# SyncE's transfers of the first batch in an order of their own

## The edit

SyncE no longer runs `body(-1)`. A function `first_batch()` issues the same transfers in another order: the first half's store, the loads of heads 0 to 3, the second half's store, the loads of heads 4 to 7, the loads of heads 8 to 15, the load of x for batch 2, the store of batch 1's first half, batch 0's first maxima rows, and last the loads of batch 1's first half of the stacks. The other engines' programs are unchanged.

```diff
--- before.py
+++ after.py
@@ -368,20 +368,19 @@
                     sp.dma_start(parts_d[n % 2, side, :, half * 8:(half + 1) * 8, :, :].rearrange("s h d t -> (h d) s t"),
                                  parts[:, 2 * side + half, :, :]).then_inc(half_stored[half], 16)
 
+            def load_heads(n, first, heads, done, sides=(0, 1)):
+                hs = slice(first, first + heads)
+                for side in sides:
+                    stack, order = ((q_stack, Q_PARTS), (k_stack, K_PARTS))[side]
+                    for g, part in enumerate(order):
+                        sp.dma_start(stack[DH * g:DH * (g + 1), n % 2, hs, :],
+                                     parts_d[n % 2, side, part, hs].rearrange("h d t -> d h t")).then_inc(done, 16)
+
             def load_stacks(n, half):
 
                 wait(sp, st_full, ST_UNITS * (NG * (n - 2) + 2 * half + 2))
                 sp.wait_ge(half_stored[half], 32 * (n + 1))
-                pieces = [(8 * half, 8, half_loaded[n % 2][half])]
-                if n == 0 and half == 0:
-
-                    pieces = [(0, 4, quarter_loaded), (4, 4, half_loaded[0][0])]
-                for first, heads, done in pieces:
-                    hs = slice(first, first + heads)
-                    for side, stack, order in ((0, q_stack, Q_PARTS), (1, k_stack, K_PARTS)):
-                        for g, part in enumerate(order):
-                            sp.dma_start(stack[DH * g:DH * (g + 1), n % 2, hs, :],
-                                         parts_d[n % 2, side, part, hs].rearrange("h d t -> d h t")).then_inc(done, 16)
+                load_heads(n, 8 * half, 8, half_loaded[n % 2][half])
 
             def load_w2(q):
                 es = slice(2 * q, 2 * q + 2)
@@ -396,6 +395,21 @@
                 for k in range(KD):
                     sp.dma_start(wrout[:, k, :], w_router[:, k * P:(k + 1) * P].rearrange("e p -> p e"), allow_slow_non_contiguous=True).then_inc(w_loaded, 16)
 
+            def first_batch():
+
+                store_parts(0, 0)
+                sp.wait_ge(half_stored[0], 32)
+                load_heads(0, 0, 4, quarter_loaded)
+                store_parts(0, 1)
+                load_heads(0, 4, 4, half_loaded[0][0])
+                sp.wait_ge(half_stored[1], 32)
+                load_heads(0, 8, 8, half_loaded[0][1])
+                sp.wait_ge(mv_full, MV["X1", 0] + 1)
+                load_x(2, 0, x_loaded[0])
+                store_parts(1, 0)
+                load_maxima(0, 0)
+                load_stacks(1, 0)
+
             def body(b):
                 core, post, nxt, ahead, late = flags(b)
                 n = b + 1
@@ -422,9 +436,6 @@
                     load_maxima(b, 1)
                 if nxt:
                     load_stacks(n, 1)
-                if b == -1:
-                    store_parts(1, 0)
-                    load_stacks(1, 0)
                 if post:
 
                     sp.wait_ge(mv_done, MV["J1", b - 1] + 1)
@@ -448,7 +459,8 @@
             sp.wait_ge(consts_made, 1)
             for q in range(2):
                 sp.dma_start(out[TOK + q * P:TOK + (q + 1) * P, :], pad[:, q, 0:D]).then_inc(x1_stored[q], 16)
-            for b in range(-1, B):
+            first_batch()
+            for b in range(B):
                 body(b)
 
             def store_table(which):
```

## What the kernel has to compute

```python
x = x + attn(layernorm(x))          # qkv = y @ c_attn_w + b; softmax(q k^T / 4, causal) @ v; @ c_proj_w + b
x = x + experts(layernorm(x))
# experts: logits = y @ router_w.T; top 2 of 8, softmax over the two
# out = sum over the two: weight * (gelu(y @ w1[e]) @ w2[e])
```

## Where the time went without the edit

| | before |
|---|---|
| time, median of 3 runs | 825.18 us (822.07 to 850.07) |
| the profiled execution's own time | 820.64 us |
| its span | 818.7 us |
| TensorE busy | 722.2 us (88%) |
| VectorE busy | 566.4 us (69%) |
| ScalarE busy | 442.3 us (54%) |
| GpSimd busy | 359.6 us (44%) |
| DMA, mean over the span | 134 GB/s |

### Profiler output for the unedited kernel

How to read it: one execution, slowest core, us unless ns; L and a number is a source line. 1 busy time by engine, 2 the same in 40 slices (tenths; PEclk the granted TensorE clock), 3 DMA queues, 4 the chain that set the end, 5 groups by cost and what they waited for, 6 DMA issues and landing times.

```text
span 818.7 us, 16343 instructions
## 1 busy us (share of the span) xinstructions
PE 722.2 (88%) x5662; PEld 516.8 (63%) x5662; DVE 566.4 (69%) x1539; ACT 442.3 (54%) x767; POOL 359.6 (44%) x524
## 2 busy tenths in 40 slices
PE   4755998999999999999999988889998999999992
PEld 2413554555555555555555544369998899999992
DVE  6753876588788688688687679868675566665651
ACT  3401674465466466465565456555664565665550
POOL 3300443133633533533533525804756564556544
PEclk9955999999999999999999999989999999999997
DMA  5497449719819609808818826416789887877763
GB/s 140 145 167 89 98 53 191 90 30 157 173 41 189 168 8 191 153 33 164 144 38 158 154 50 208 149 53 167 162 195 231 191 167 162 180 165 163 159 132 40
DMA packets 100345, 109.35 MB, mean 134 GB/s; under 512 B 11624, under 2 KB 87913, under 8 KB 100265
## 3 DMA queue, kind: packets, MB, share of 16 engines
q1 hardware_dynamic: 85849, 89.36, 49.5%
q0 software_dynamic: 14416, 18.95, 13.9%
HBM read 69.69 MB, written 38.10 MB: 132 GB/s over the span
## 4 chain that ended last, share of the span: by engine, by line
PE 35%; DMA 20%; DVE 16%; POOL 8%; issue 7%; ACT 7%; SPq 6%; POOLq 1%; DVEq 0%; ACTq 0%
DMA out_rows<-y_sb,rows_sb 11%; DVE mx L1128 7%; POOL out_rows L1710 5%; PE ps L610 4%; PE ps L572 4%; SPq L383 4%; PE ps L595 4%; PE ps L650 4%; PE ps L790 4%; PE ps L551 3%; DMA stacks<-parts_d 3%; ACT probs L877 3%; PE ps L808 3%; DMA parts_d<-parts 2%; PE ps L665 2%
## 5 line engine op out<-in xcount | busy, mean ns | idle before, releaser
L1128 DVE TENSOR_REDUCE mx<-ps 128x1 f32<-128x512 f32 (+3 forms) x352 | 221.4, 637 | 112.6 <-PE ps L574 111.0
L877 ACT ACTIVATE probs<-ps 128x512 f32<-128x512 f32 x320 | 186.9, 598 | 188.4 <-PE ps L595 187.3
L1621 POOL TENSOR_SCALAR_AFFINE_SELECT probs<-probs 128x256 f32<-128x256 f32 (+1 forms) x320 | 119.9, 382 | 267.6 <-ACT probs L877 266.2
L1710 POOL DMA_INDIRECT out_rows<-y_sb,rows_sb x78 | 129.3, 1658 | 127.6 <-DMA out_rows<-y_sb,rows_sb 73.5
L572 PE MATMUL ps<-stacks 96*128 96x256 bf16 (+3 forms) x512 | 144.2, 316 | 29.3 <-DVE mx L1128 15.5
L595 PE MATMUL ps<-stacks 99*128 99x512 bf16 (+3 forms) x512 | 121.2, 301 | 11.8 <-DMA stacks<-mxT 7.9
L572 PEld LDWEIGHTS ps<-stacks 96*128 96x128 bf16 x512 | 50.9, 100 | 88.2 <-DVE mx L1128 50.1
L574 PE MATMUL ps<-mask_bf,ident_bf 128*128 128x128 bf16 x512 | 104.0, 228 | 0.0
L610 PE MATMUL ps<-probs,held 128*32 128x512 f32 (+3 forms) x1024 | 97.4, 454 | 0.9 <-POOL probs L1621 0.8
L808 PE MATMUL ps<-w_hi,hT_hi 128*128 x312 | 91.3, 293 | 2.6 <-DVE y_sb L1492 1.5
L790 PE MATMUL ps<-eT_hi,w_hi 128*128 128x256 f32 x312 | 89.1, 286 | 1.8 <-DVE eT_lo L1476 1.8
(11 more groups left out here) (177 smaller groups left out, 1375.7 us busy)
## 6 DMA issues: line engine op xcount, KB each, us to landing
stacks<-parts_d SPq DMA_DIRECT2D x180, 128.0 KB, 6.1
held<-in_L_ffn_w SPq DMA_DIRECT2D x39, 512.0 KB, 4.8
parts_d<-parts SPq DMA_DIRECT2D x32, 384.0 KB, 3.1
rows_sb<-rows_d SPq DMA_DIRECT2D x39, 258.0 KB, 3.2
held<-in_L_attn_x SPq DMA_DIRECT2D x8, 512.0 KB, 8.8
x_res<-in_L_attn_x SPq DMA_DIRECT2D x8, 512.0 KB, 4.8
out_rows<-x_res SPq DMA_DIRECT2D x8, 512.0 KB, 6.0
stacks<-in_L_ffn_w SPq DMA_DIRECT2D x4, 1024.0 KB, 9.8
```

The source lines that it names most:

```text
L877: act.activation(probs[:, g % 2, u, :], ps[:, BANK_ST + u % 2, :], ACT.Exp, scale=SCALE).then_inc(exp_done, 1)
L1128: dve.tensor_reduce(mx[:, i, h:h + per], bank.rearrange("p (h k) -> p h k", h=per), AX, ALU.max).then_inc(max_taken, 1)
L1621: pool.affine_select(out=view, in_=view, compare_op=ALU.is_ge, fill=0.0, base=0, pattern=pattern, channel_multiplier=-1).then_inc(masked, 1)
L1710: pool.indirect_dma_start(out, bass.IndirectOffsetOnAxis(ap=rows_sb[:, i % NSLOT, r, D + 1:D + 2].bitcast(U32), axis=0), y_sb[:, i % NSLOT ...
```

## Forecast, written ahead of the run

TensorE was taken to bound most of the kernel but to starve in the first batch; starting the transposed scores near 62.5 instead of 74.34 saves 12 us: 825.2 - 12 = 813 us, range 807 to 821.

## On the chip

The kernel now needs 1.4% less time.

The kernel after the change took 810.71 us (median of 4 runs, 809.49 to 812.69), the kernel before beside it 825.85 us (median of 4 runs, 822.07 to 850.07). The ratio is 0.9863, 95% interval 0.9824 to 0.9902: 1.4% or about 11 us faster, within 2%. The ratio leaves out the disturbed execution at 850.07. The two medians lie 15.1 us apart, more than the ratio says, on four runs each; the kernel before took 822.15 us as the median of the 18 runs made beside the experiments, 11.4 us above 810.71, and the text reckons with 11 us. The range of 807 to 821 held the result, and the forecast 813 was 2.3 us high.

A forecast was written before the change was run, and what follows sets the result against it.

The forecast's parts named there:

- the maxima wait would vanish: First batch, TensorE ahead of the transposed scores: the 7.89 us wait for the first maxima rows goes, rows landing near 62.
- the third group would start 4 to 5 us earlier: First batch: loads of heads 8 to 15 issued from about 39.4, landing at 52 to 53 at about 145 GB/s.
- the x load and batch 1's store, ahead of the maxima rows, would take 9 us: SyncE's queue, first batch: these 1.25 MB take 9 us; maxima rows go out near 57 behind them, landing near 62.
- the scores would start near 62.5, 12 us saved: First batch, TensorE: transposed scores start near 62.5 in place of 74.34, saving 12 us.
- the second group would lose 1 us behind the store: First batch: the second group's loads, now behind the second half's store, may cost 1 us.
- batch 1's stack would land in time: Batch 1's stack, issued from about 59, lands near 72, before its use about 14 us after the scores' start.
- the strongest way to no gain: Transfers trade places on full DMA engines, batch 1's stack lands late, TensorE at half clock waits there: all 12 us lost, 825 us.
- the lead would last to the end: After the first batch: all later work shifts by the 12 us saved, TensorE being busy to the end.

## Looking back

### Why the prediction was right, and where it missed

Some terms first. TensorE works the 16 heads of a batch in four groups of four. A group needs its stack loads: in batch 0, the first two groups need heads 0 to 7 and the third needs the loads of heads 8 to 15. After that come the transposed scores, here called the scores, which need the maxima rows. SyncE issues all these transfers one after the other.

**The main cause.** Batch 0's first maxima rows, three small DMAs, had stood on SyncE behind a wait for batch 1's store and behind the 12 loads of batch 1's stack. Putting them ahead of these loads, alone, in the kernel before, took it from 822.15 to 814.56 us (ratio 0.9913, 0.9885 to 0.9940). The rest of the change without it (the second half's store ahead of the loads of heads 4 to 7, and the x load for batch 2 behind those of heads 8 to 15) gave 820.88 us (ratio 0.9981, 0.9960 to 1.0003), no measurable gain. The whole change has ratio 0.9863 (0.9824 to 0.9902).

**That the maxima wait would vanish: right.** TensorE's wait of 7.89 us ahead of the first transposed scores is gone; they follow the group ahead of them at once, at 64.37 us in place of 74.34, 10.0 us earlier.

**That the third group would start 4 to 5 us earlier, because its loads go out from 39.4 and land at 52 to 53: wrong in size.** It started 1.9 us earlier, at 55.25 in place of 57.12. Two terms were off. The loads of heads 8 to 15 were issued from 40.47, which is 3.2 us earlier than the 43.66 of before and not 4.3. From that issue to the group's start it then took 14.8 us, where it had taken 13.5. The bytes were also counted light: 24 loads of 65,536 bytes, 12 of 131,072 and two stores of 393,216 are 3.93 MB, not 3.75. From the first issue at 26.51 to the start at 55.25 that is a mean of 137 GB/s, not 145. The DMA engines weren't full all that time; the last row is the x load and batch 1's store (windows of the changed kernel; the last two numbers of a row are DMA share and GB/s):

```profile
38.00:42.00 4.00, 2.89 (x18) 1.71 (x18) 3.07 (x6) 0.00 (x0) 0.00 (x0) 0.55 0.43 127
46.00:54.00 8.00, 4.52 (x24) 1.97 (x22) 4.59 (x9) 0.00 (x0) 0.00 (x0) 0.50 1.16 123
55.00:58.00 3.00, 2.50 (x8) 0.65 (x8) 1.98 (x5) 0.00 (x0) 0.00 (x0) 0.50 1.08 366
```

The 148 GB/s that the forecast leaned on was the mean of 42 to 50 us before the change, and its first 2 us, with other transfers still landing, moved 175 GB/s. The stack loads alone moved 134 to 138 GB/s in that profile and 123 in that of the changed kernel; with the old order otherwise kept and only the maxima rows moved they went at 117. So the missing speed is not shown to come from the new order. Nor did it come from the transfers behind: with the x load and batch 1's store held back until the loads had landed, the loads moved 119 GB/s and the third group started 29.3 us after the first load, against 123 GB/s and 28.7 us without that hold. The Trainium skill, DMA: Bandwidth & Descriptors, section Two DMAs through the same engine are not ordered, says that within one queue of one DMA engine descriptors start in order but are pipelined. The trace agrees with the start in order: the 1.31 MB of x load and store were issued from 46.14 on, yet the rate stayed at 123 GB/s to 54 us and rose to 366 from 55 to 58 us, when the loads had landed.

**That the x load and batch 1's store, ahead of the maxima rows, would take 9 us: more than twice too much.** At the 366 GB/s of the last row above the 1.31 MB take 3.6 us, an estimate, and the engines were idle from 58 us on. The forecast had priced them at about the rate of the stack loads. Both kinds go in packets of about 1 KB (1126 packets for 1.10 MB from 55 to 58.2 us, 1351 for 1.23 MB from 44 to 54), so the packets' size doesn't tell them apart. Each stack load fills 16 partitions, the x load 128; whether that is the reason no run shows.

**That the scores would start near 62.5, 12 us saved: 2 us too much.** They started at 64.37, 10.0 us earlier. The third group takes 8.6 us from its start to the next group's either way (57.12 to 65.70, now 55.25 to 63.84), so what it starts too late passes on to the scores; it started 2 to 3 us after the forecast's 52 to 53, and the scores 1.9 after 62.5. The forecast had the maxima rows go out near 57 and land near 62. They were ready only 4.3 us after the third group's start and went out at 59.58, into idle DMA engines. No row of the changed kernel shows their landing, only that TensorE didn't wait for them. The overpriced 9 us changed nothing at the end, as the rows waited for the third group and not for the queue.

**That the second group would lose 1 us behind the store: right.** A new wait of 1.42 us stands ahead of it (0.60 and 0.64 us in two other profiles with this store in the same place). It didn't reach the end, since the third group waits for its loads in any case.

**That batch 1's stack would land in time: right.** TensorE waited for stack loads 3 times in the first 110 us, 1.42 and 4.47 us of them in batch 0, and the third is the 0.89 us ahead of the very first group; nothing of batch 1. So the strongest way to no gain, that the transfers only trade places on full DMA engines, did not come: between 58 and 62 us the DMA engines stood idle in the changed kernel, and the maxima rows use that gap.

```profile
58.00:60.00 2.00, 1.73 (x10) 0.72 (x8) 1.36 (x4) 0.57 (x1) 0.00 (x0) 0.50 0.01 3
60.00:62.00 2.00, 1.67 (x8) 0.74 (x9) 1.57 (x4) 0.00 (x0) 0.00 (x0) 0.50 0.04 8
```

(Windows of the changed kernel, same columns.) Before the change the share was 1.17 from 62 to 64 us, with batch 1's loads.

**That the lead would last to the end: right.** It was 10.0 us at the scores and 11.1 us in the span. That later 1 us isn't settled: the lead was 9.0 us at 500 us and 11.4 us when the last batch's rows were stored (553.56 to 542.13), and single executions of the kernel before differ by as much and more (819.26 to 826.90 in its 18 runs). The near hit of 813 is thus partly luck. The forecast took 12 us from 825.18. The start was some 3 us too high, by the 822.15 that 18 later runs gave, and the 12 us stand against 11; the two errors left 2.3 us.

**How the parts add up.** The maxima rows' place alone gave 7.6 us, the rest of the change alone 1.3, the latter within its uncertainty. The traces say why the rest needs the maxima rows: with them left behind batch 1's loads, the third group did start 1.8 us earlier against the first load, but TensorE's wait for the maxima was then 9.41 us and the scores began at 74.94. An earlier group counts only when the next thing it feeds isn't held by something else. Which part of the rest matters is open. With the second half's store put back behind the loads of heads 4 to 7, the kernel kept its time, 811.24 us (ratio 0.9856, 0.9822 to 0.9890). What then still differs from moving the maxima rows alone (814.56 us, 0.9913, 0.9885 to 0.9940) is the place of batch 2's x load. So the x load's place may be worth those 3 us; the intervals overlap slightly, and no run moved it by itself.

### What to carry to other kernels

On an engine that issues transfers in program order, look for the small transfer that the busiest engine waits for and ask which waits and which bulk loads stand ahead of it: a bulk load for a later stage behind it costs nothing so long as it has slack. Improve the last link first; an earlier start upstream shows nothing while a later wait still ends it. And take a transfer's rate from a stretch that holds only that kind of transfer, and from more than one profile: here one kind moved 117 to 136 GB/s and another 366, in packets of the same size.

### What was not expected of the hardware

The same transfers ran at different rates in different executions with the DMA engines as full. Windows of the kernel before (first) and of the kernel with only the maxima rows moved (second), whose transfers up to there are the same:

```profile
46.00:54.00 8.00, 3.22 (x20) 1.68 (x18) 3.52 (x7) 0.00 (x0) 0.00 (x0) 0.50 1.16 136
46.00:54.00 8.00, 3.41 (x20) 1.68 (x18) 3.71 (x7) 0.00 (x0) 0.00 (x0) 0.50 1.16 117
```

The third group started at 57.12 and 58.69. In the other four profiles this window reads 119 to 127 GB/s. So a single trace places such a landing no better than within about 1.5 us, and the 1.9 us between the starts before and after is no surer than that. Counted from the first stack load, the third group starts at 30.9 and 32.5 us in the two profiles of the old order, and at 28.7, 29.1 and 29.3 in the three with the earlier store: earlier in each, by 1.6 to 3.8 us.

TensorE's granted clock fell to its lower level, 1.2 GHz, near 39 us in both kernels (TensorE had been busy 2.36 and 2.67 us of the 4 us from 34 on) and stayed there through the waits. Windows of the changed kernel, then of the kernel before:

```profile
58.00:67.00 9.00, 8.26 (x41) 4.19 (x40) 6.71 (x13) 1.80 (x4) 0.58 (x2) 0.50 0.52 74
67.00:75.00 8.00, 7.15 (x38) 4.54 (x38) 4.08 (x8) 4.96 (x10) 2.77 (x6) 0.87 1.16 130
```

```profile
58.00:67.00 9.00, 7.45 (x36) 3.12 (x34) 7.17 (x15) 0.57 (x1) 0.00 (x0) 0.50 0.92 117
67.00:75.00 8.00, 0.66 (x2) 0.28 (x3) 0.24 (x1) 0.02 (x1) 0.00 (x0) 0.50 1.05 141
75.00:85.00 10.00, 9.15 (x42) 5.42 (x41) 4.84 (x8) 5.90 (x11) 2.98 (x7) 0.75 0.01 2
```

A clock of 0.50 is 1.2 GHz, 1.00 is 2.4 GHz. From the clock's mean in the windows in which it rose (0.87 in 67 to 75, 0.75 in 75 to 85), it was back at about 69.1 us with the change and 80.0 before, 5 to 6 us after the scores had started, with TensorE at work without a gap from their start in both. The scores and what runs with them up to the wait for ScalarE took 10.13 us (64.37 to 74.50) in place of 10.55 (74.34 to 84.89), so the earlier clock may have given back some 0.4 us of the 11, an estimate, beside the 10.0 that the waits gave.
